# Sixteen score matmuls in one run over four row groups, and a new order of VectorE's maxima and subtractions

**Profile.** One profiled execution on the slowest core, in us unless ns is written; L12 is line 12 of the kernel. 1 busy time (PEld: TensorE's weight loads), 2 busy tenths in 40 slices (PEclk: granted clock), 3 DMA queues, 4 the chain that ended last, 5 costly groups with the idle time before them and its releaser, 6 DMA issues.

```text
span 622.0 us, 16119 instructions
## 1 busy us (share of the span) xinstructions
PE 573.1 (92%) x5247; PEld 495.6 (80%) x5248; DVE 374.4 (60%) x1159; ACT 260.3 (42%) x672; POOL 158.7 (26%) x284
## 2 busy tenths in 40 slices
PE   1899999999999999999618999999999999999995
PEld 1678777777777787778417999999999999999994
DVE  4787888888887888887455444444444444444430
ACT  1354555555555555554302333333333333333331
POOL 3011332333233323321411222222222222222221
PEclk9999999999999999999858999999999999999999
DMA  4434444544444445534132111101111101110000
GB/s 126 124 132 146 148 141 144 160 158 142 140 154 162 128 153 148 151 120 148 46 125 96 36 34 37 35 32 52 32 35 32 35 33 35 47 35 31 26 4 0
DMA packets 34655, 55.46 MB, mean 89 GB/s; under 512 B 5309, under 2 KB 24256, under 8 KB 34496
## 3 DMA queue, kind: packets, MB, share of 16 engines
q1 hardware_dynamic: 29664, 45.41, 23.7%
q0 software_dynamic: 3408, 8.66, 3.6%
q10 hardware_dynamic: 1552, 1.00, 0.5%
HBM read 45.14 MB, written 10.82 MB: 90 GB/s over the span
## 4 chain that ended last, share of the span: by engine, by line
PE 83%; ACT 8%; issue 3%; DVE 2%; DMA 2%; SPq 1%; POOL 1%; ACTq 0%; POOLq 0%; DVEq 0%
PE scores L782 23%; PE sums L772 22%; PE transfer L399 11%; PE scores L408 11%; PE sums L426 5%; ACT p_t L355 4%; PE sums L446 3%; PE sums L416 3%; ACT pv_t L367 3%; PE sums L480 2%; PE sums L424 1%; PE transfer L757 1%; DMA b_sb<-in_b_cols 1%; DVE shifted L527 0%; DVE smax L520 0%
## 5 line engine op out<-in xcount | busy, mean ns | idle before, releaser
L742 ACT ACTIVATE hid<-scores,b_now 128x128 f32<-128x128 f32 x312 | 89.1, 369 | 178.4 <-PE scores L782 178.4
L782 PEld LDWEIGHTS scores<-t_nt,w_now 128*128 128x128 f32 x1248 | 147.2, 194 | 2.8 <-ACT t_nt L733 0.9
L782 PE MATMUL scores<-t_nt,w_now 128*128 128x128 f32 x1248 | 147.6, 277 | 0.5 <-ACT t_nt L733 0.5
L772 PE MATMUL sums<-w_sb,hid 128*128 x624 | 141.2, 379 | 1.1 <-ACT hid L742 1.1
L772 PEld LDWEIGHTS sums<-w_sb,hid 128*128 128x128 f32 x624 | 115.5, 190 | 15.4 <-issue 1.3
L801 DVE COPY w_now<-w_sb 128x2048 f32 x39 | 47.9, 1228 | 97.6 <-PE scores L782 94.2
L355 ACT ACTIVATE p_t<-transfer 128x512 f32<-128x512 f32 x128 | 69.7, 595 | 85.9 <-PE transfer L399 85.7
L520 DVE TENSOR_REDUCE smax<-scores 128x8 f32<-128x1024 f32 x64 | 78.0, 1218 | 41.5 <-PE scores L408 41.5
L527 DVE TENSOR_TENSOR shifted<-scores,smax 128x1024 f32<-128x1024 f32 x64 | 77.3, 1208 | 1.1
L408 PE MATMUL scores<-k_t,q_t 32*128 32x128 f32 x1024 | 75.0, 288 | 1.6 <-ACT q_t L355 1.6
L715 POOL TENSOR_TENSOR rs<-ve,cst 128x1 f32<-128x1 f32 x39 | 22.0, 565 | 207.4 <-DVE ve L820 207.4
(11 more groups left out here) (100 smaller groups left out, 585.7 us busy)
## 6 DMA issues: line engine op xcount, KB each, us to landing
w_sb<-in_experts SPq DMA_DIRECT2D x32, 512.0 KB, 4.1
k_t<-in_ctx_heads SPq DMA_DIRECT2D x32, 256.0 KB, 2.6
t_in<-routed SPq DMA_DIRECT2D x39, 136.0 KB, 2.2
v_one<-in_ctx_rows SPq DMA_DIRECT2D x32, 136.0 KB, 2.1
x_sb<-in_x SPq DMA_DIRECT2D x32, 128.0 KB, 1.9
xr_sb<-in_x SPq DMA_DIRECT2D x32, 128.0 KB, 2.1
b_sb<-in_b SPq DMA_DIRECT2D x1, 1024.0 KB, 5.0
routed<-pad SPq DMA_DIRECT2D x5, 136.0 KB, 2.1
```

Of the source, the lines that this page charges most:

```text
L742: act.activation(hid[p][:, c, :], psum_s[p][:, c, :], ACT.Relu, bias=b1_now[p][:, c:c + 1]).then_inc(hid_read, 1)
L772: last = pe.matmul(psum_m[p][:, 0:D], hid[p][:, c, :], w2, start=(c == 0), stop=(c == FC - 1))
L782: last = pe.matmul(psum_s[p][:, c, :], w_now[p][:, k, P * c:P * c + P], t_nt[p][:, k, :], start=(k == 0), stop=(k == KC - 1))
```

**Old kernel.**

| what | before |
| --- | --- |
| median of 3 runs | 623.84 us (623.64 to 624.66) |
| profiled execution | 623.8 us, span 622.0 us |
| TensorE busy, 100 to 200 us | 98.34 us |
| VectorE busy, 100 to 200 us | 82.14 us |
| ScalarE busy, 100 to 200 us | 55.36 us |
| granted TensorE clock, 30 to 290 us | 1.00 of full speed |
| score matmuls, whole execution | 75.0 us busy, 1024 instructions |
| value matmuls (L416), whole execution | 40.5 us busy, 1024 instructions |

**Reference program.**

```python
def xattn(x, cond_k, cond_v, w_proj, b_proj):      # 16 heads, d = 16, T = S = 128
    scale = 1.0 / jnp.sqrt(jnp.sqrt(jnp.float32(d)))
    q = x.reshape(B, T, H, d) * scale
    k = cond_k.reshape(B, S, H, d) * scale
    v = cond_v.reshape(B, S, H, d)
    scores = jnp.einsum('bthd,bshd->bhts', q, k)
    w = jax.nn.softmax(scores.astype(jnp.float32), axis=-1)
    out = jnp.einsum('bhts,bshd->bthd', w, v).reshape(B, T, W)
    return out @ w_proj.T + b_proj

def ffn(x, Wr, br, W1, b1, W2, b2):                # 8 experts, 256 -> 1024 -> 256
    logits = xf @ Wr.T + br
    expert_idx = jnp.argmax(logits, axis=-1)
    h = jax.nn.relu(jnp.einsum('td,efd->etf', xf, W1) + b1[:, None, :])
    y = jnp.einsum('etf,edf->etd', h, W2) + b2[:, None, :]
    return y[expert_idx, jnp.arange(xf.shape[0])]

x = x + xattn(layernorm(x), ctx, ctx, w_proj, b_proj)
x = x + ffn(layernorm(x), Wr, br, W1, b1, W2, b2)
```

**Change tried.** The sixteen score matmuls of a batch go out in one run, in which four neighbours use the four row groups, instead of two runs of eight over two row groups each. The run stands behind the transposes of the second half (`p2`, `p3`), and one semaphore tells that it is done. VectorE takes both maxima, then both subtractions, and then its other work of the step; before, it took maximum 0, subtraction 0, maximum 1, and subtraction 1 after most of the other work.

```diff
--- before.py
+++ after.py
@@ -190,7 +190,7 @@
         x_in, row_out = ([sem(f"{n}{i}") for i in range(4)] for n in ("x_in", "row_out"))
         k_in, v_in, xr_in = sems("k_in"), sems("v_in"), sems("xr_in")
         stats1, root1, shift1, norm1 = sem("stats1"), sem("root1"), sem("shift1"), sem("norm1")
-        scores_done = sems("scores_done")
+        scores_done = sem("scores_done")
         row_max = sem("row_max")
         shifted_done = sems("shifted_done")
         ring_full, ring_read = sem("ring_full"), sem("ring_read")
@@ -257,7 +257,7 @@
             def _(sp):
                 def step(s):
                     if s.has(-1, 1):
-                        sp.wait_ge(scores_done[1], s.item(-1))
+                        sp.wait_ge(scores_done, s.item(-1))
                     if s.has(-5):
                         p = s.side(-5, 4)
                         if s.fixed and s.has(-5, 4):
@@ -399,15 +399,15 @@
                         last = pe.transpose(psum_r[s.bank(name)][:, P * c:P * c + P], part, ident)
                     last.then_inc(ring_full, 1)
 
-                def scores(s, half):
+                def scores(s):
 
                     k = k_t[s.side(-1)]
                     for g in range(PER):
-                        for j in range(2 * half, 2 * half + 2):
+                        for j in range(GROUPS):
                             rows = slice(ROWS * j, ROWS * j + ROWS)
-                            last = pe.matmul(psum_s[half][:, PER * (j % 2) + g, :], q_t[rows, g, :], k[rows, g, :],
+                            last = pe.matmul(psum_s[j // 2][:, PER * (j % 2) + g, :], q_t[rows, g, :], k[rows, g, :],
                                              start=True, stop=True)
-                    last.then_inc(scores_done[half], 1)
+                    last.then_inc(scores_done, 1)
 
                 def weigh(side, half):
 
@@ -452,16 +452,14 @@
                     if s.has(3):
                         pe.wait_ge(norm2, s.item(3) + 1)
                         transposes(s, "n", [x2n[:, P * c:P * c + P] for c in range(KC)])
-                    if s.has(-1):
-                        pe.wait_ge(ring_read, s.ring("q") + 1)
-                        pe.wait_ge(k_in[s.side(-1)], 16 * (s.turn(-1) + 1))
-                        scores(s, 0)
                     if s.has(0):
                         pe.wait_ge(shifted_done[1], s.item(0) + 1)
                         for n in range(2, 4):
                             transposes(s, f"p{n}", [shifted[1][:, 4 * n - 8 + j, :] for j in range(4)])
                     if s.has(-1):
-                        scores(s, 1)
+                        pe.wait_ge(ring_read, s.ring("q") + 1)
+                        pe.wait_ge(k_in[s.side(-1)], 16 * (s.turn(-1) + 1))
+                        scores(s)
                     if s.has(1):
                         pe.wait_ge(o_done, s.item(1) + 1)
                         flat = o_sb[:, :, :].rearrange("p h d -> p (h d)")
@@ -516,7 +514,7 @@
 
                 def largest(s, half):
                     b = s.item(0)
-                    dve.wait_ge(scores_done[half], b + 1)
+                    dve.wait_ge(scores_done, b + 1)
                     dve.tensor_reduce(smax[:, 8 * half:8 * half + 8], psum_s[half][:, :, :], AX.X, ALU.max).then_inc(row_max, 1)
 
                 def shift(s, half):
@@ -535,10 +533,9 @@
                     b1_, b2_, b4, b5, bw = (s.item(lag) for lag in (1, 2, 4, 5, -4))
                     if n0:
                         largest(s, 0)
-                    if n0:
+                        largest(s, 1)
                         shift(s, 0)
-                    if n0:
-                        largest(s, 1)
+                        shift(s, 1)
                     if nw:
                         dve.wait_ge(x_in[s.side(-4, 4)], 16 * (s.turn(-4, 4) + 1))
                         if s.has(-4, 1) and not s.has(0, 1):
@@ -598,8 +595,6 @@
                         if not n4:
                             dve.wait_ge(stats2, CHAIN * b2_ + 1)
                         dve.bn_aggr(mv2[s.side(2)][:, :], st2[:, :]).then_inc(stats2, 1)
-                    if n0:
-                        shift(s, 1)
                     if n1:
                         sums = psum_m[1][:, :].rearrange("p (h e) -> p h e", h=H)
                         dve.wait_ge(back_done, b1_ + 1)
```

**Estimate beforehand.** The prediction took a loop over TensorE and VectorE to bound the changed kernel: 3.65 + 3.83 + 1.02 + 1.25 = 9.75 us a batch, 0.82 more than 8.93, 26 us over 32 batches, so 650 us, range 638 to 668.

**After the run.** Change in run time: +6.8%.

The changed kernel takes 666.47 us (median of 4 runs, 663.48 to 668.51) against 623.96 us before (median of 4 runs): ratio 1.0676, 95% interval 1.0634 to 1.0717. It is slower by 42.5 us. The profiled execution took 666.49 us, with a span of 664.6 us.

The account below looks back on a forecast made before the run.

Parts of the forecast that it names:

- That TensorE set the pace before: Attention stage, between 100 and 200 us: TensorE sets the pace, busy 98.34 us against VectorE's 82.14.
- Four row groups shorten the run: Merged score run: 32 instructions take about 1.25 us instead of 2.18; TensorE's own work falls by 0.93 us a batch.
- The loop: Score run, VectorE's two maxima and first subtraction, then TensorE's transposes to the next run's end: 9.75 us a batch.
- That the change costs 0.82 us in each of 32 batches, 26 us in all: Attention stage: the period rises 0.82 us from 8.93, 26 us over 32 batches, giving 650 us; FFN stage untouched.
- That VectorE's longer chain hides under TensorE's work: Attention stage: 0.93 us a batch comes off whole, for 594 us; chance of faster by over 0.2%: 0.04.

**Why the forecast held in its direction and loop, and where it was short.**

**The main cause.** TensorE idles 1.69 us in every batch behind the first few, waiting for VectorE's first subtraction. VectorE can begin a batch only when all sixteen score matmuls are done, takes both maxima before the first subtraction, and the score run stands at the end of TensorE's step, with only about 2 us of other work behind it. An ordinary batch takes 9.87 us instead of 8.93. With the run moved ahead of the second half's transposes, and VectorE's new order kept (with one wait added that guards a buffer), the kernel took 619.45 us (ratio to the kernel before 0.990) instead of 666.47.

**The parts.** VectorE's new order alone, on the kernel before, made it 4.0% slower (650.1 us). The merged score run alone, with VectorE's order of before, made no measurable difference (ratio 0.9985, interval 0.996 to 1.0011). Both together cost 6.8%. The costs don't add up: with two score runs the first maximum is taken while TensorE is still at the second half, and TensorE waits 0.54 us a batch for the first subtraction; with the merged run both maxima come behind it, and TensorE waits 1.69 us.

**That TensorE set the pace before; right.** It was busy 98.34 of 100 us, and is now busy 82.88 of 100 us in a longer kernel. The binding resource became a chain over two engines.

**Four row groups shorten the run; right, and by a little more than estimated.** The forecast took 1.25 us for the 32 instructions; they take 1.11 us (157.34 to 158.45), 35 ns each instead of 68 with two groups. The 1.25 us came from the value matmuls, at 0.63 us for 16. That is the duration of their row, which overlaps with what follows; from their start to the next start, at 152.46 in the kernel before, it is 0.56 us, and 32 at that pace are 1.12 us.

```profile
152.46 0.66 PE L399 MATMUL transfer<-cst,q_pad 128*128 128x128 f32 x4
```

The value matmuls are also another kind of packing (all 128 rows and 17 columns each, into four groups of output rows); that the scores reach the same pace was a guess, which came out. The Trainium skill's page "TensorEngine Tiling (Array Packing)", section "PSUM Bottleneck", says that such packing speeds up TensorE but not what empties PSUM behind it. The trace agrees: reading the scores out of PSUM takes VectorE as long as before, 1.22 us for a maximum and 1.22 us for a subtraction in both kernels.

**The loop; right, the sum 0.12 us short.** The forecast had 3.65 us from the run to the first transposes (measured 3.75), 3.83 us from there to the second ones (3.79), 1.02 us for those (1.22) and 1.25 us for the run (1.11): 9.75 against 9.87 us. The sum is this close because its misses partly cancel, 0.10 and 0.20 us too little in two terms against 0.04 and 0.14 us too much in the other two. The second transposes take longer because their second group now waits for a PSUM bank that ScalarE is still emptying; the score run used to stand between.

**That the change costs 0.82 us in each of 32 batches, 26 us in all; this step failed.** It took every batch as an ordinary one at full clock, which gave 650 us against 666.47. That the time still lies under the forecast's upper end of 668 us is in part luck, for no term of the forecast stands for what was missing. From the first maximum of one batch to that of the next there are 31 spacings; the last 28, at the length of an ordinary batch, did cost 25.3 us. Two things were missing.
- The clock. In seven of these 28 spacings the granted clock fell to 0.50 (1.2 GHz) after the idle time, and the batch took 11.11 to 11.25 us: 9.5 us together beyond an ordinary batch. The trace of before showed 1.00 in this stage, and the forecast has no word on the clock although it put 1.75 us of idle time into every batch. With 12 transposes of the identity put into the gap, whose results are overwritten, the clock was 1.00 in all these batches, none was long, and the kernel took 653.21 us. The Trainium skill's page "TensorE: Matmul & The Clock Gate", section "What's actually happening", says that the half rate is the default and that activity lifts it; these runs agree as far as they go, with 0.95 on average between 100 and 200 us with the gap and 1.00 with the gap filled. The same 1.69 us also stand ahead of the ordinary batches, which kept 1.00; why the clock fell in every third or fourth batch and not in the others is not shown.
- The first three spacings of the batches. There TensorE has few stages of the pipeline to run, so less hides the chain: in the first two of them it idles 3.61 us ahead of the first transposes. They take 29.87 us together against 23.24, 6.6 us more, where 0.82 each would be 2.5. A part of this is the clock again, 0.50 from 33 to 34 us; with the gap filled the three took 28.22 us, though the clock fell once there too (0.50 from 29 to 32 us). How the 6.6 us divide between chain and clock is not shown.

**That VectorE's longer chain hides under TensorE's work; rightly held unlikely.** For a faster kernel the transposes had to start within 1.9 us of the scores. They start after 3.75 us.

**A reading that the runs corrected.** The second maximum ahead of the first subtraction was at first thought to be all that VectorE's order costs. With the two alternated, the kernel still took 647.2 us: TensorE's transposes back waited 0.99 us for the logits, which VectorE reads only after both maxima and both subtractions. With the logits read ahead of the second subtraction as well, it took 622.78 us (ratio 0.9966). The order change lengthens two loops of nearly equal length (9.87 and 9.69 us a batch), and only the longer one shows in the trace of the change.

**What to carry to other kernels.**

Merging the two score runs into one packed run saved 1.1 us of TensorE's time a batch but put the first result that VectorE can use at the end of the run. Before such a change, add up the loop from the run over the other engine and back, and look for work that can stand behind the run: moving the run ahead of 1 us of transposes turned 6.8% slower into 1.0% faster here. A wait of TensorE can cost more than its own length, here 1.35 us more in seven batches; if a change puts one into every batch, look at the granted clock as well. And when a wait is removed, the next loop can be close behind: here it was only 0.18 us a batch shorter.

**What the runs showed of the hardware that was not expected.**

The clock fell to 0.50 in about every third or fourth batch with one idle gap of 1.69 us a batch (busy 82.88 of 100 us, clock 0.95 on average). In the kernel that alternates maximum and subtraction, the idle time came in two pieces, 0.69 and 0.99 us (busy 82.42 of 100 us), and the clock stayed at 1.00.
